# A graph block on one core: centered weights from TensorE, clearing shared by three engines, and a written-out node pass of VectorE

**Trace summary.** The page is one execution under the profiler, slowest core; times in us unless marked ns, Lnnn a source line. Parts: engine busy times, 40 slices in busy tenths (PEclk is TensorE's granted clock), DMA queues, the critical chain, the costliest instruction groups (busy, mean ns, idle before and its releaser), DMA issues.

```text
span 669.0 us, 15657 instructions
## 1 busy us (share of the span) xinstructions
PE 544.6 (81%) x4555; PEld 465.0 (70%) x4556; DVE 486.7 (73%) x1875; ACT 253.4 (38%) x685; POOL 412.7 (62%) x441
## 2 busy tenths in 40 slices
PE   0008999989999589998989898989898989899820
PEld 0004767758989478887878787878787878788710
DVE  4984667656574487787878787877777787888766
ACT  3494333326767143333333333333333333333302
POOL 7266565646777477776767676767676767670005
PEclk9999999997999899999999999999999999999955
DMA  9256567663555444443444443444344444441006
GB/s 239 79 143 176 157 177 227 188 219 96 165 155 154 116 130 130 128 134 117 127 118 124 120 122 118 125 118 128 118 124 114 126 119 119 118 121 31 1 0 191
DMA packets 58762, 87.18 MB, mean 130 GB/s; under 512 B 13310, under 2 KB 45581, under 8 KB 58702
## 3 DMA queue, kind: packets, MB, share of 16 engines
q0 software_dynamic: 18816, 51.41, 27.4%
q1 hardware_dynamic: 38864, 33.38, 16.7%
q10 hardware_dynamic: 1022, 1.59, 0.8%
HBM read 70.33 MB, written 16.00 MB: 129 GB/s over the span
## 4 chain that ended last, share of the span: by engine, by line
PE 55%; DVE 25%; issue 8%; DVEq 5%; ACT 4%; ACTq 1%; DMA 0%; SPq 0%
PE bank L1428 8%; PE bank L1440 8%; PE bank L1242 8%; PE bank L1409 7%; PE bank L1281 7%; PE bank L1362 3%; DVE work L1025 3%; PE bank L1352 3%; DVE cnt L847 3%; PE bank L1289 2%; DVEq L837 2%; PE bank L1399 2%; PE bank L1246 2%; DVE onehot L832 2%; DVE node_w L1207 1%
## 5 line engine op out<-in xcount | busy, mean ns | idle before, releaser
L498 POOL DMA_INDIRECT rows<-table,src_t x392 | 376.0, 959 | 180.8 <-PE bank L1246 87.1
L1242 PEld LDWEIGHTS bank<-onehot,rows 128*128 128x128 f16 x1568 | 85.1, 99 | 67.4 <-issue 61.2
L1242 PE MATMUL bank<-onehot,rows 128*128 128x96 f16 x1568 | 99.5, 207 | 35.5 <-DVE cnt L847 25.7
L832 DVE TENSOR_SCALAR onehot<-keyrow,key_t 128x96 f16<-128x96 f16 x392 | 89.3, 269 | 52.2 <-issue 19.3
L1409 PE MATMUL bank<-node_w,acc 128*125 128x256 f32 x400 | 97.5, 388 | 0.0
L1428 PE MATMUL bank<-work,node_w 128*128 128x125 f32 x800 | 95.4, 277 | 1.0 <-ACT work L674 1.0
L1428 PEld LDWEIGHTS bank<-work,node_w 128*128 128x128 f32 x800 | 91.4, 192 | 1.6 <-ACT work L674 1.6
L1440 PE MATMUL bank<-node_w,work 128*125 128x256 f32 x400 | 90.6, 379 | 0.8 <-ACT work L689 0.8
L845 DVE TENSOR_TENSOR acc<-bank,acc 128x192 f32 x196 | 69.9, 357 | 20.2 <-PE bank L1246 16.5
L1409 PEld LDWEIGHTS bank<-node_w,acc 128*125 128x125 f32 x400 | 74.3, 191 | 10.5
L1440 PEld LDWEIGHTS bank<-node_w,work 128*125 128x125 f32 x400 | 73.1, 188 | 11.0 <-ACT work L689 1.0
(11 more groups left out here) (226 smaller groups left out, 808.0 us busy)
## 6 DMA issues: line engine op xcount, KB each, us to landing
rows<-table,src_t POOLq DMA_INDIRECT x392
xt_d<-acc SPq DMA_DIRECT2D x25, 125.0 KB
work<-xt_d SPq DMA_DIRECT2D x25, 125.0 KB, 2.9
work<-xn_d SPq DMA_DIRECT2D x24, 128.0 KB
work<-base_d SPq DMA_DIRECT2D x24, 128.0 KB
xn_d<-acc SPq DMA_DIRECT2D x25, 112.0 KB
base_d<-work SPq DMA_DIRECT2D x25, 112.0 KB
out<-node_w SPq DMA_DIRECT2D x5, 560.0 KB
```

Source lines behind the costliest of these rows:

```text
L498: return pool.indirect_dma_start(into, None, table, bass.IndirectOffsetOnAxis(ap=idx, axis=0))
L832: dve.tensor_scalar(onehot[:, span(slots[k], 1), :].rearrange("p o n -> p (o n)"), keyrow[:, :], key_t[:, k, span(g, 1)], None, ALU.is_equ ...
L1242: pe.matmul(bank[b][:, h * WIN:(h + 1) * WIN], rows_k[k][:, part * C + h * P:part * C + (h + 1) * P], hot_k[k], start=k == 0 and part == 0 ...
```

**Starting point.**

| | us |
|---|---|
| time, median of three (lowest to highest) | 669.95 (669.37 to 670.07) |
| profiled execution, its own time | 670.7 |
| its span | 669.0 |
| mean granted TensorE clock | 0.963 |

**Reference program.**

```python
xn = layernorm(x)                                  # 3125 x 256
# graph part: out = xn @ root + bias + sum_r mean over edges of relation r of (xn[src] @ rel[r])
u0 = rgcn(xn, src, dst, edge_type)
a = sigmoid(concat(u0, xn) @ att.T + att_bias)
gnn = tanh(u0) * a + xn * (1 - a)
# mixer, 8 heads of 32
qkv = (xn @ w_qkv + b_qkv).reshape(N, 8, 96)
q, k, v = split(qkv, 3)                            # each head: 32 of q, 32 of k, 32 of v
k = ln(k) * kln_g + kln_b                          # mean and variance over the 32 of a head
v = ln(v) * vln_g + vln_b
kv = einsum('hnd,hne->hde', k, v) / N
ret = einsum('hnd,hde->hne', q, kv) + xn
mix = gelu(ret @ w1 + b1) @ w2 + b2 + xn
x1 = x + gnn + mix
# routed feed-forward: the 1561 nodes with the largest weight get gelu(xn2 @ W1 + b1) @ W2 + b2
xn2 = layernorm(x1)
weights = xn2 @ wr + br
out = x1 + xn2 + where(chosen, ffn(xn2) * weights, 0)
```

**Patch.**

- The weights of k and v are centered by TensorE: twelve transposes of `wqkv`, three ScalarE copies, 32 small matmuls with a matrix "identity minus 1/32 in blocks", two ScalarE copies. The bias goes the same way in a few columns, split by VectorE into three 16-bit parts and turned back. VectorE's `center_weights` is gone.
- Clearing: ScalarE clears five planes of the accumulator, one after each chunk; VectorE clears the other three before its first statistics; GpSimd clears the lower half of the counts, and ScalarE the upper half, and the ends of six planes, during the key and value pass.
- The node pass of VectorE is written out for all tiles. The columns of a tile's six groups are loaded one at a time between the start of an operation of the tile before and the wait for its end (`beside`), no longer six at once at the head of the tile.
- The first loads of the node pass (`xt_d`, `xn_d`) are issued after the store of tile 21 and no longer after that of tile 24. Two takes of turned rows move to later chunks, and the square root's table is loaded earlier.

```diff
--- before.py
+++ after.py
@@ -42,6 +42,7 @@
 HCHUNKS = HIDDEN // P
 LOW = CAP_NODE + NODES
 PLANE_TILES = 4
+CLEARED = 5
 CHUNKS = ((0, 2), (2, 4), (4, 8), (8, 12), (12, 16), (16, 20), (20, 24), (24, 25))
 LEFT_AT = 14
 DVE_TILES = 15
@@ -95,9 +96,11 @@
 
         self.start, self.n = start, 0
 
-    def __call__(self, ins):
+    def __call__(self, ins, beside=None):
         self.n += 1
         ins.then_inc(self.sem, 1)
+        if beside is not None:
+            beside()
         self.eng.wait_ge(self.sem, self.start + self.n)
 
 
@@ -128,6 +131,7 @@
         acc4 = acc[:, :].rearrange("p (h r n) -> p h r n", h=2, r=RELS)
         cnt = sb("cnt", [P, RELS * NP], u16)
         cnt3 = cnt[:, :].rearrange("p (r n) -> p r n", n=NP)
+        count_words = cnt[:, :].bitcast(f32).rearrange("p (r n) -> p r n", n=NP // 2)
         blocks = sb("blocks", [P, P], f32)
         node_w = sb("node_w", [P, 6666], f32)
         fw = node_w[:, 0:4096]
@@ -198,13 +202,17 @@
         ends_at = LOW + 512 * PLANE_TILES
         rest_at = start_of(TILES)
         kvn = acc[:, rest_at:rest_at + 8 * (P + 1)].rearrange("p (b k n) -> p b k n", b=2, k=4)
-        bkv = acc[:, rest_at + 1032:rest_at + 1544]
         last_plane = (2 * RELS - 1) * NP + LOW
         sq = acc[:, last_plane:last_plane + 1024].rearrange("p (b n) -> p b n", b=2)
         wkv = acc[:, last_plane + 1024:last_plane + 2048].rearrange("p (a n) -> p a n", a=2)
         wqkv = node_w[:, 4096:5632].rearrange("p (a n) -> p a n", a=2)
         bqkv = ctmp[:, 0:768]
-        means = work[:, 3600:3648]
+        wqkvT = acc[:, last_plane:last_plane + 1536].rearrange("p (k n) -> p k n", k=6)
+        centering = acc[:, rest_at + 1032:rest_at + 1160]
+        bias_rows = acc[:, rest_at + 1160:rest_at + 1550].rearrange("p (k n) -> p k n", k=6)
+        bias_raw, bias_left = acc[:, rest_at + 1550:rest_at + 1556], acc[:, rest_at + 1556:rest_at + 1562]
+        bias_hi = acc[:, rest_at + 1562:rest_at + 1565].bitcast(bf16)
+        bias_lo = acc[:, rest_at + 1565:rest_at + 1568].bitcast(bf16)
         xstat = work[:, 3700:3850].rearrange("p (t k) -> p t k", t=TILES)
         xstd = work[:, 3850:3875]
 
...
@@ -404,12 +415,10 @@
             for i in range(TILES):
                 sp.wait_ge(mixed, i + 1)
                 store_rows(base_d, i, m_out[i % 4], base_stored[i % 4])
-
-            def load_turned(t):
-                sp.dma_start(n_xt.rearrange("p h n -> p (h n)"), tile_of(t, xt_d)).then_inc(n_xt_in, 16)
-
-            load_turned(Tile(None, 0))
-            load_rows(n_xn, Tile(None, 0), xn_d)
+                if i == TILES - 4:
+                    load_turned(Tile(None, 0))
+                    load_rows(n_xn, Tile(None, 0), xn_d)
+
             for k in range(4):
                 sp.wait_ge(base_stored[k], 32 * len(range(k, TILES, 4)))
             load_rows(n_base, Tile(None, 0), base_d)
@@ -462,7 +471,7 @@
                 pool.tensor_scalar(cmp_g[:, blk, :], thr, gcol[:, blk:blk + 1], None, ALU.is_le)
             link(pool.tensor_scalar(cap_g, gcol, EARLY - 0.5, float(NO_CAP), ALU.is_gt, ALU.mult))
             link(pool.tensor_scalar(cap_g, cap_g, float(CAP_NODE), None, ALU.add))
-            pool.memset(cnt[:, :].bitcast(i32), 0).then_inc(cnt_cleared, 1)
+            pool.memset(count_words[:, :, 0:LOW // 2].bitcast(i32), 0).then_inc(cnt_cleared, 1)
 
             pool.wait_ge(edges_in, 16 * 9)
             pool.tensor_copy(dst_f, dst_g)
@@ -554,7 +563,8 @@
                 act.dma_start(ap[full:full + 1, 1, 0:TAIL], d[EDGES - TAIL:EDGES].rearrange("(p n) -> p n", p=1))\
                   .then_inc(edges_in, 16)
             act.wait_ge(eps_ready, 1)
-            clear(planes[:, 0:RELS, 0:LOW])
+
+            act.activation(small[:, 43:44], eps_col, ACT.Sqrt)
 
             def deviation(c):
                 lo, hi = CHUNKS[c]
@@ -592,14 +602,26 @@
                 if c + 1 < len(CHUNKS):
                     deviation(c + 1)
                 normalize(c)
-                if c == 3:
+                if c == 0:
+                    act.wait_ge(wkv_turned, 1)
+                    for k in range(3):
+                        last = act.activation(wqkvT[:, 2 * k:2 * k + 2, :].rearrange("p k n -> p (k n)"), bank[1 + k][:, :],
+                                              ACT.Copy)
+                    last.then_inc(wkvt_ready, 1)
+                if c == 1:
+                    act.wait_ge(wkv_centered, 1)
+                    for a in range(2):
+                        last = act.activation(wkv[:, a, :], bank[a][:, :], ACT.Copy)
+                    last.then_inc(wkv_ready, 1)
+                if 0 < c <= CLEARED:
+                    last = clear(planes[:, c - 1:c, 0:LOW])
+                    if c == CLEARED:
+                        last.then_inc(acc_cleared, 1)
+                if c == 4:
                     take_sources()
-                if c == 4:
+                if c == 6:
                     take_bases()
-            clear(planes[:, 0:6, ends_at:NP])
-            clear(planes[:, RELS:2 * RELS, 0:LOW]).then_inc(acc_cleared, 1)
-
-            act.wait_ge(weights_in, 32)
+
             for a in range(2):
                 last = act.activation(wq[:, a, :].rearrange("p (h j) -> p h j", h=HEADS),
                                       wqkv[:, a, :].rearrange("p (h t j) -> p h t j", h=HEADS, t=3)[:, :, 0, :], ACT.Copy)
@@ -625,6 +647,10 @@
                     act.activation(wqT.rearrange("p a n -> p (a n)"), bank[7][:, :], ACT.Copy).then_inc(wqt_ready, 1)
                 if i == LEFT_AT:
                     take_flags()
+                if 6 <= i < 6 + RELS:
+                    clear(count_words[:, i - 6:i - 5, LOW // 2:NP // 2])
+                if i == 6 + RELS:
+                    clear(planes[:, 0:6, ends_at:NP])
 
             for i in range(TILES + 1):
                 kv_step(i)
@@ -723,10 +749,16 @@
             dve.memset(blocks[:, :], 0.0)
             dve.memset(biases[:, :, C:C + 1], 0.0)
             dve.memset(kvn[:, :, :, P:P + 1], 1.0)
+            dve.memset(bias_rows, 0.0)
             link(dve.memset(vrow[0:1, :], 0.0))
             dve.sem_inc(vrow_zero, 1)
             for h in range(4):
-                dve.memset(blocks[h * HEADC:(h + 1) * HEADC, h * HEADC:(h + 1) * HEADC], 1.0)
+                last = dve.memset(blocks[h * HEADC:(h + 1) * HEADC, h * HEADC:(h + 1) * HEADC], 1.0)
+            link(last)
+            dve.wait_ge(pool_consts, 1)
+            dve.scalar_tensor_tensor(centering, blocks[:, :], -1.0 / HEADC, ident[:, :], ALU.mult, ALU.add)\
+               .then_inc(centering_ready, 1)
+            dve.memset(planes[:, CLEARED:2 * RELS, 0:LOW], 0.0).then_inc(rest_zeroed, 1)
 
             def take_stats(c):
                 lo, hi = CHUNKS[c]
@@ -778,48 +810,43 @@
                 link(dve.tensor_tensor(rest, rest, lo, ALU.subtract))
                 return dve.tensor_copy(parts[64:65, :], rest[64:65, :])
 
-            def center_weights():
-                dve.wait_ge(weights_in, 32)
-                kv_view = wqkv.rearrange("p a (h t j) -> p a h t j", h=HEADS, t=3)
-                for a in range(2):
-                    for t in range(2):
-                        dve.reduce_sum(means[:, 16 * a + 8 * t:16 * a + 8 * t + 8], kv_view[:, a, :, 1 + t, :], axis=AX.X)
-                for t in range(2):
-                    last = dve.reduce_sum(means[0:PARTS, 32 + 8 * t:40 + 8 * t],
-                                          bqkv[0:PARTS, :].rearrange("p (h t j) -> p h t j", h=HEADS, t=3)[:, :, 1 + t, :],
-                                          axis=AX.X)
-                link(last)
-                link(dve.tensor_scalar(means[:, 0:32], means[:, 0:32], 1.0 / HEADC, None, ALU.mult))
-                link(dve.tensor_scalar(means[0:PARTS, 32:48], means[0:PARTS, 32:48], 1.0 / HEADC, None, ALU.mult))
-                for a in range(2):
-                    for t in range(2):
-                        m = 16 * a + 8 * t
-                        dve.tensor_tensor(wkv[:, a, C * t:C * t + C].rearrange("p (h j) -> p h j", h=HEADS),
-                                          kv_view[:, a, :, 1 + t, :],
-                                          means[:, m:m + 8].rearrange("p (h o) -> p h o", o=1).broadcast_to([P, HEADS, HEADC]),
-                                          ALU.subtract)
-                for t in range(2):
-                    m = 32 + 8 * t
-                    last = dve.tensor_tensor(
-                        bkv[0:PARTS, C * t:C * t + C].rearrange("p (h j) -> p h j", h=HEADS),
-                        bqkv[0:PARTS, :].rearrange("p (h t j) -> p h t j", h=HEADS, t=3)[:, :, 1 + t, :],
-                        means[0:PARTS, m:m + 8].rearrange("p (h o) -> p h o", o=1).broadcast_to([PARTS, HEADS, HEADC]),
-                        ALU.subtract)
-                link(last)
-                split(kv_parts[:, :], bkv[0:PARTS, :], 2 * C, kv_split).then_inc(wkv_ready, 1)
+            def take_bias():
+
```

(102 more changed lines are left out.)

**Predicted.** The prediction took TensorE, VectorE and GpSimd, each near 15 us a tile, to bound the node pass at 15.5 us. Start, handover and node pass summed as 670 - 6 - 3 - 20 = 641 us, range 631 to 654.

**Outcome.** Faster: a run takes 3.7% less time than it did.

The changed kernel takes 645.35 us (median of four, 643.99 to 646.84) against 670.01 us before in the same session; the ratio is 0.9633, interval 0.9609 to 0.9656. The profiled execution took 643.99 us, its span 642.3 us, the mean granted clock 0.969.

What follows compares the result with a forecast made beforehand.

Steps and rivals of the forecast that it cites:

- The step on the loads: Node pass: loads beside operations, with constant addresses, give VectorE 1.5 to 1.9 us a tile back.
- the node term: Node pass, 24 tiles at 16.3 us: 15.5 us a tile, 20 us saved in all, bounds 10 to 28.
- three engines that disturb each other: Node pass: TensorE, VectorE and GpSimd, each near 15 us a tile, disturb each other, so 15.5 us a tile.
- The start: Before the gathers: centering moved to TensorE frees about 9 us of VectorE; table comes 6 us earlier, 3 to 9.
- The handover: Into the node pass: the first load, issued three tiles earlier, leaves TensorE's path, saving 3 us with the issue.
- The strongest way to the other side: VectorE's written-out code supplied slower, 1 us a tile net loss, ScalarE's evictions eat early gain: 691 us; slower had 0.03.

**Why the prediction came out near, from two steps that missed in opposite ways.**

The forecast was 641 us in a range of 631 to 654; 645.35 us was measured, against 670.01 us before.

**The main cause of the gain is the written-out node pass of VectorE.** With everything else of the change kept and this pass put back into its loop the kernel took 669.91 us, as before (ratio 0.9999, interval 0.9988 to 1.001); with this pass alone changed it took 646.11 us. In the loop, VectorE's sequencer calculates addresses from registers and issues each operation with no lead, so its work adds to VectorE's. The loop's own count and branch are small, 0.20 us in two tiles. This is VectorE over the loop's two tiles before (start us, us, engine, operation, [idle before]):

```profile
401.43 0.43 DVE L1078 TENSOR_TENSOR acc<-work 125x256 f32 x1
403.70 0.49 DVE L832 TENSOR_SCALAR onehot<-keyrow,key_t 128x96 f16<-128x96 f16 x2 [1.84 <-issue]
...
418.42 0.43 DVE L1078 TENSOR_TENSOR acc<-work 125x256 f32 x1
419.67 0.49 DVE L832 TENSOR_SCALAR onehot<-keyrow,key_t 128x96 f16<-128x96 f16 x2 [0.82 <-PE bank L1246]
...
434.35 0.42 DVE L1078 TENSOR_TENSOR acc<-work 125x256 f32 x1
```

The first tile took VectorE 17.0 us (401.86 to 418.85 us) with no wait for TensorE in it, the second 15.9 us (418.85 to 434.77 us); the 0.82 us in it is put down to TensorE, but a load of the six columns of 0.83 us stands in the same gap. After, a tile goes like this:

```profile
397.45 0.36 DVE L872 TENSOR_TENSOR acc<-bank,acc 128x192 f32 x1 [1.71 <-PE bank L1288]
...
412.49 0.36 DVE L872 TENSOR_TENSOR acc<-bank,acc 128x192 f32 x1 [1.74 <-PE bank L1288]
```

These are 15.04 us with 1.74 us of waiting for TensorE, so VectorE needs 13.3 us. The chain of waits before shows the head of a tile:

```profile
403.44 0.03 issue
403.48 0.06 DVEq L831
403.54 0.05 issue
403.59 0.05 DVEq L832
403.64 0.06 issue
403.70 0.06 DVE onehot L832
```

The Trainium skill, page "Perfetto Trace Analysis", section "Sequencer Loop", says that a sequencer pushes engine instructions into a queue and executes control instructions itself. The trace agrees on the second: the sequencer's own entries, 0.05 and 0.06 us each, stand ahead of the one-hot. A lead shows only in the written-out code, where VectorE stands at most 1.0 us for a load of up to 1.4 us at the head of a tile; in the loop it stood 1.84 us.

**The step on the loads credited the wrong half of the change.** The prediction gave the hidden loads, with constant addresses, 1.5 to 1.9 us a tile. With the code written out but all six loads back at the head of the tile the kernel took 645.57 us, no different from 645.35 us. Written out, a part of the load falls under running operations, as the sequencer is ahead of VectorE; for the rest VectorE stands 13.1 us in all, and its wait for TensorE's sums is 13.8 us shorter for it (25.9 us instead of 39.7 us). In a loop the place of the loads does matter: six separate loads between one-hots and sums made the kernel 690.7 us, against 669.91 us with six at once at the head, since each stood in VectorE's path with 0.3 us and the work around it. Loads beside running operations in a loop were not run.

**The size of the node term was too small: 20 us forecast, 27.5 us measured.** VectorE's need in a tile was put at 15.1 us, which is the 17.0 us without the 1.84 us of idle time before the first one-hot; it is 13.3 us. The five short gaps of 0.15 to 0.35 us before other operations, 1.19 us together, shrank to one of 0.19 us, and from the start of a pair of one-hots to its sum, six times in a tile, it now takes 0.31 to 0.50 us instead of 0.41 to 0.63 us. So VectorE left the contest, and the forecast's 15.5 us a tile, from three engines that disturb each other, came out as 15.07 us ((584.2 - 222.5) / 24), before 16.21 us ((611.2 - 222.1) / 24), which the forecast had at 16.3 us; its own numbers give 0.8 us saved a tile where it wrote 0.85 us. Of the 30.2 us that TensorE waited for VectorE, 3.6 us are left. What limits a tile now no run tells apart: TensorE is busy 156.94 of 160 us, and GpSimd issues 126 gathers in the same 160 us, one in 1.27 us, where its shortest spacing (0.95 us and 0.30 us ahead) is 1.25 us, 15.0 us for a tile's twelve. The waits speak for GpSimd as well: in 261 gathers from 230 to 560 us it never stood longer than 0.3 us, where before it stood up to 1.0 us for TensorE. That three engines near 15 us add 0.5 us to each other's tile did not come true.

**The start was wrong in sign: 6 us earlier forecast, 3.8 us later measured.** The prediction counted the 9 us that VectorE was freed of and ScalarE's evictions, and left the 32 small matmuls at "may wait", without a price. They took 13.86 us, and ScalarE (10.76 us) and VectorE (11.24 us) both stood for them, since their programs take the results between chunks. With these products in 12 matmuls of 128 columns, 5.49 us, the kernel took 636.29 us and the first key and value product came 8.7 us earlier, at 48.6 us. With the centering on VectorE as before it took 639.03 us, and that product came at 49.6 us. So the premise of the term failed too: VectorE's 9 us did stand in the chain, but taking them off it was worth 1.0 us at the start even with the wide matmuls, since the chain then runs over the load of x (to 8.9 us), 5.5 us of matmuls and ScalarE's evictions. Clearing shared by three engines, with the earlier load of the square root's table, was the part of the start that paid, 3.9 us; the centering on TensorE cost 7.7 us as written.

**The handover came out as forecast:** 3 us. The stretch from the first key and value product to the first own product lost 3.4 us, and the 2.33 us wait for the first load is gone. It stayed at 168.2 us in the kernel with VectorE's node pass alone changed and took 165.2 to 166.0 us in every kernel with the earlier loads; these have the moved clears too, and no run parts the two.

**The strongest way to the other side did not come up.** Written-out code that is supplied too slowly would have shown as time before VectorE's operations that ended in "issue"; from 230 to 600 us it is 0.3 us in all, and 3.6 us in three waits in the kernel with that pass alone changed.

That the sum came within 4.4 us of the time was luck in part: the start was 9.8 us worse than forecast and the node pass 7.5 us better, with 2 us in other places and in the scatter of the runs.

**What to carry to other kernels.**

Where a loop's engine shows many short gaps that end in "issue" or in its sequencer's entries, count them as one cost: written out nearly all of them went here, and the loads of registers then came out of the engine's slack. Before moving work to an idle TensorE, count its passes, as a narrow one here cost nearly as much as one of 128 columns, see at which clock it will run, and ask which engines' programs must wait for the result in order. A part that is slower can hide in a change that is faster: time it with the part put back.

**What the runs showed of the hardware.**

fp32 matmuls of up to 128 columns cost by the pass. A matmul of 32 columns ran as two passes of 217 ns, one of 128 columns as two of 229 ns. TensorE ran these passes at its lower level of 1.2 GHz: in the written-out kernel with the six loads at the head of a tile, whose trace has the clock there, the granted clock is 0.50 from 15 to 30 us while TensorE is busy without a gap, after it had stood idle from 10 to 13 us. The weight loads tell it in ns (min/median/max), first in the centering and the bias columns of the changed kernel, then in the same bias columns of the kernel with wide matmuls, which ran at the higher level of 2.4 GHz:

```profile
L1312 PEld LDWEIGHTS bank<-acc x64: 287/333/333, 13.5 to 26.9; 128*128 128x128 f32 x64
L1317 PEld LDWEIGHTS bank<-onesf,ctmp x12: 283/328/333, 27.3 to 29.6; 1*128 1x128 f32 x12
```

```profile
L1319 PEld LDWEIGHTS bank<-onesf,ctmp x12: 181/187/187, 18.8 to 20.0; 1*128 1x128 f32 x12
```

The trace of the changed kernel itself prints a granted clock of 1.00 there, with the same 333 ns; where the printed clock and the durations differ in a first stretch, the durations decide. In the node pass, at the higher level, 32 passes of 125 columns took 3.64 to 3.84 us, 114 to 120 ns each. Wider ones do cost by the column: 16 passes of 256 columns took 3.47 us there, 217 ns each.

By the Trainium skill, page "TensorE: Matmul & The Clock Gate", section "LDWEIGHTS (loading the stationary operand)", a weight load takes its number of columns divided by 1.2 in ns; an estimate from that is 107 ns for 128 columns. The spacing at the higher level is near it (114 ns at the least); at the lower level it is about twice that, 217 ns.
